# Context tokens and their inverse deviations in 128 rows instead of 124

### What does this kernel compute?

```python
def _layernorm(x, gamma, beta):
    mu = jnp.mean(x, axis=-1, keepdims=True)
    var = jnp.mean(jnp.square(x - mu), axis=-1, keepdims=True)
    return (x - mu) * jax.lax.rsqrt(var + LN_EPS) * gamma + beta
...
q_in = _layernorm(decoder_hidden, gamma, beta)
kv_in = _layernorm(encoder_output, gamma, beta)      # encoder_output = ctx_1024
q = q_in @ Wqkv[:D_MODEL].T
k = kv_in @ Wqkv[D_MODEL:2 * D_MODEL].T
v = kv_in @ Wqkv[2 * D_MODEL:].T
q, k = _rope(q, cos, sin), _rope(k, cos, sin)
attn = softmax(q @ k.T * SCALE + _temporal_bias(L_q, L_kv))
attended = attn @ v
...
x = x + _L0_xattn_ref(_layernorm(x), ctx_1024, ...)
x = x + _L0_ffn_ref(_layernorm(x), ...)              # tanh of three linear layers
x = x + _L1_xattn_ref(_layernorm(x), ctx_1024, ctx_1024, mask, ...)
x = x + _L1_ffn_ref(_layernorm(x), ...)              # two of eight experts
```

### Which lines change?

Each load of context tokens now writes all 128 partitions instead of 124. For batch 0, the host adds four empty rows to `ctx_first`. For batches 1 to 3, the context is padded to 1664 = 128 x 13 tokens and still laid with 13 consecutive tokens in a row, so that the rows from the 125th on are empty. The inverse deviations of batches 1 to 3 are computed and stored in 128 rows of 13 into a scratch tensor of 1664 values a batch; the two loads back read what they read before. The statistics instructions keep their rows.

```diff
 def load_tokens(n):
     t0, t1 = CHUNKS[n]
-    sp.dma_start(tok[0:TS, t0:t1, :].rearrange("p t d -> p (t d)"), G["ctx_first"][:, D * t0:D * t1]).then_inc(tok_in[n], 16)
+    sp.dma_start(tok[:, t0:t1, :].rearrange("p t d -> p (t d)"), G["ctx_first"][:, D * t0:D * t1]).then_inc(tok_in[n], 16)
...
 def store_rstd(b):
     sp.wait_ge(rs_ready, b + 3)
-    sp.dma_start(G["r_dram"][b].rearrange("(p t) -> p t", t=KT), rs_row[0:TS, :]).then_inc(r_out, 16)
+    sp.dma_start(G["r_dram"][b].rearrange("(p t) -> p t", t=KT), rs_row[:]).then_inc(r_out, 16)
...
-    sp.dma_start(rs_t[:], G["r_dram"][b].rearrange("(t p) -> t p", p=TS)).then_inc(rt_in, 16)
+    sp.dma_start(rs_t[:], G["r_dram"][b, 0:SKP].rearrange("(t p) -> t p", p=TS)).then_inc(rt_in, 16)
...
 def power_of_rows(b):
     pool.wait_ge(var_done, b + 3)
-    pool.tensor_tensor(rs_row[0:TS, :], rs_row[0:TS, :], power[0:TS, 0:KT], ALU.pow).then_inc(rs_ready, 1)
+    pool.tensor_tensor(rs_row[:], rs_row[:], power[:, 0:KT], ALU.pow).then_inc(rs_ready, 1)
...
 def load_token_rows(b):
     act.wait_ge(bn_done, KT * b)
-    act.dma_start(tok[0:TS].rearrange("p t d -> p (t d)"), G["ctx_rows"][b]).then_inc(tok_all_in, 16)
+    act.dma_start(tok[:].rearrange("p t d -> p (t d)"), G["ctx_rows"][b]).then_inc(tok_all_in, 16)
...
-act.dma_start(tok[0:TS, CHUNKS[2][0]:KT, :].rearrange("p t d -> p (t d)"), G["ctx_first"][:, D * CHUNKS[2][0]:]).then_inc(tok_in[2], 16)
+act.dma_start(tok[:, CHUNKS[2][0]:KT, :].rearrange("p t d -> p (t d)"), G["ctx_first"][:, D * CHUNKS[2][0]:]).then_inc(tok_in[2], 16)
...
-    dve.tensor_scalar(rs_row[0:TS, :], mv[0:TS, :, 1], EPS, None, ALU.add).then_inc(var_done, 1)
+    dve.tensor_scalar(rs_row[:], mv[:, :, 1], EPS, None, ALU.add).then_inc(var_done, 1)
...
-    rows = np.concatenate([ctx, np.zeros((NB, SKP - SK, D), ctx.dtype)], 1)
+    rows = np.concatenate([ctx, np.zeros((NB, 128 * KT - SK, D), ctx.dtype)], 1)
+    first = np.zeros((128, KT, D), ctx.dtype)
+    first[0:TS] = rows[0, 0:SKP].reshape(KT, TS, D).transpose(1, 0, 2)
...
-        "ctx_first": rows[0].reshape(KT, TS, D).transpose(1, 0, 2).reshape(TS, KT * D), "ctx_rows": rows.reshape(NB, TS, KT * D),
+        "ctx_first": first.reshape(128, KT * D), "ctx_rows": rows.reshape(NB, 128, KT * D),
...
-    G["r_dram"] = nc.dram_tensor("r_scratch", (NB, SKP), F32).ap()
+    G["r_dram"] = nc.dram_tensor("r_scratch", (NB, 128 * KT), F32).ap()
```

### What did one profiled run look like?

One profiled execution on the slowest core, in us unless ns is written; L12 is line 12 of the kernel. 1 busy time (PEld: TensorE's weight loads), 2 busy tenths in 40 slices (PEclk: granted clock), 3 DMA queues, 4 the chain that ended last, 5 costly groups with the idle time before them and its releaser, 6 DMA issues.

```text
span 615.6 us, 15308 instructions
## 1 busy us (share of the span) xinstructions
PE 521.8 (85%) x6318; PEld 262.0 (43%) x6318; DVE 279.5 (45%) x718; ACT 431.0 (70%) x492; POOL 167.4 (27%) x199
## 2 busy tenths in 40 slices
PE   7369794887888989889999999999998999999960
PEld 4144342443444555445555544444443444344330
DVE  5443841686459625575252233234353445344064
ACT  1316653675476868678878997899979888997901
POOL 4344813648356803674011000100001000000000
PEclk9578986999699999999999999999999999999976
DMA  6757873445935671358165358018512911100000
GB/s 180 156 153 206 258 234 89 119 146 178 312 108 154 201 243 41 89 189 246 30 123 124 118 127 185 29 29 179 126 38 76 207 50 38 28 2 10 2 1 12
DMA packets 51437, 74.39 MB, mean 121 GB/s; under 512 B 11026, under 2 KB 39926, under 8 KB 51362
## 3 DMA queue, kind: packets, MB, share of 16 engines
q1 hardware_dynamic: 41474, 38.31, 25.4%
q0 software_dynamic: 5632, 24.07, 11.8%
q10 hardware_dynamic: 4256, 10.99, 6.5%
HBM read 39.85 MB, written 18.83 MB: 95 GB/s over the span
## 4 chain that ended last, share of the span: by engine, by line
PE 47%; ACT 14%; DVE 11%; issue 9%; DMA 8%; POOL 7%; SPq 2%; ACTq 0%; DVEq 0%; POOLq 0%
PE ps L496 19%; ACT probs L1089 12%; PE ps L474 12%; PE ps L409 2%; DMA ctx_normed<-r_scratch 2%; PE ps L582 2%; DMA q_side<-in_far_q 2%; DMA q_side<-q_parts 2%; DMA ctx_tokens<-in_ctx_first 1%; DMA r_scratch<-rstd_rows 1%; DVE k_swapped L1374 1%; PE ps L508 1%; PE ps L399 1%; DVE k_parts L1391 1%; POOL rstd_rows L946 1%
## 5 line engine op out<-in xcount | busy, mean ns | idle before, releaser
L1089 ACT ACTIVATE probs<-ps 124x1024 f32<-124x1024 f32 (+1 forms) x416 | 398.3, 1024 | 101.8 <-PE ps L479 74.3
L496 PE MATMUL ps<-probs,values 124*9 124x256 f32 (+1 forms) x3328 | 222.6, 386 | 3.6 <-DVE out_sums L1458 2.9
L474 PE MATMUL ps<-q_side,k_side 64*124 64x256 bf16 (+1 forms) x1664 | 163.4, 292 | 32.2 <-ACT probs L1089 28.8
L474 PEld LDWEIGHTS ps<-q_side,k_side 64*124 64x124 bf16 (+1 forms) x1664 | 80.1, 132 | 137.0 <-ACT probs L1089 99.2
L496 PEld LDWEIGHTS ps<-probs,values 124*9 124x9 f32 (+1 forms) x3328 | 71.3, 90 | 91.9 <-issue 32.2
L985 POOL TENSOR_TENSOR post_rstd<-post_rstd,power 128x2 f32<-128x2 f32 x12 | 8.5, 705 | 155.0 <-DVE post_rstd L1565 94.6
L931 POOL DMA_DIRECT2D mask_q<-in_mask x16 | 8.9, 558 | 131.1 <-DVE checks L1433 111.9
L479 PE MATMUL ps<-bias_near,bias_w 64*124 64x84 bf16 (+1 forms) x416 | 42.6, 201 | 0.0
L1374 DVE SCALAR_TENSOR_TENSOR k_swapped<-ps,beta_products,k_table_sb 32x496 f32<-32x496 f32 (+2 forms) x64 | 40.4, 632 | 0.9
L1443 DVE TENSOR_REDUCE sample_max<-ps 128x8 f32<-128x512 f32 x32 | 20.5, 685 | 39.7 <-PE ps L432 39.6
L409 PE MATMUL ps<-w_centred,ctx_turned 128*124 128x256 f32 (+1 forms) x104 | 30.1, 411 | 2.7 <-DVE k_swapped L1374 1.7
(11 more groups left out here) (213 smaller groups left out, 527.1 us busy)
## 6 DMA issues: line engine op xcount, KB each, us to landing
k_side<-k_scratch SPq DMA_DIRECT2D x24, 400.2 KB, 8.5
k_side<-k_parts SPq DMA_DIRECT2D x48, 124.0 KB, 2.4
k_scratch<-k_parts POOLq DMA_DIRECT2D x16, 372.0 KB, 5.7
q_side<-q_parts SPq DMA_DIRECT2D x69, 64.0 KB, 2.8
v_scratch<-values POOLq DMA_DIRECT2D x4, 936.0 KB, 10.1
values<-v_scratch SPq DMA_DIRECT2D x4, 936.0 KB, 14.9
v_scratch<-v POOLq DMA_DIRECT2D x12, 288.0 KB, 5.2
mask_q<-in_mask POOLq DMA_DIRECT2D x8, 400.5 KB, 3.5
```

Of the source, the lines that this page charges most:

```text
L474: last = pe.matmul(ps[0:width, bank, SQ * i:SQ * (i + 1)], kst[rows, j % 2, 2 * g + i, at], qst[rows, query_slot(j, run), 2 * g + i, :], s ...
L496: last = pe.matmul(ps[32 * i:32 * i + VC, ACC + g // 2, SQ * (g % 2):SQ * (g % 2) + SQ], v[0:rows, j % 2, t, h, :], p[0:rows, u % 4, SQ * ...
L1089: act.activation(p[0:rows, u % 4, :], ps[0:rows, s:s + 2, :].rearrange("p a n -> p (a n)"), ACT.Exp)\
```

### How fast was the old version?

| | before |
|---|---|
| time, median of 3 runs | 615.89 us (615.89 to 617.36) |
| profiled execution, own time | 617.3 us |
| profiled execution, span of the trace | 615.6 us |
| TensorE matmul busy | 521.8 us (85%) |
| ScalarE busy | 431.0 us (70%) |
| VectorE busy | 279.5 us (45%) |
| GpSimd busy | 167.4 us (27%) |
| queue q1 (hardware) | 38.31 MB, 25.4% of 16 engines |
| queue q0 (software) | 24.07 MB, 11.8% |
| queue q10 (hardware) | 10.99 MB, 6.5% |
| chain that ended last | PE 47%, ACT 14%, DVE 11%, issue 9%, DMA 8%, POOL 7% |

### What was expected?

PE and ACT set the pace over most of the span, with three transfers on the chain in the first 101 us; savings of 1, 3.5 and 5.5 us make 10 us, perhaps 1 us given back: 607 us, range 600.5 to 613.0 us.

### Did it help?

New time over old: 0.9738, so faster.

| | before | changed |
|---|---|---|
| time, median (lowest to highest) | 615.96 us (615.89 to 617.36), 4 runs | 601.14 us (596.34 to 601.87), 4 runs |
| ratio, 95% interval | | 0.9738 (0.9685 to 0.979) |
| profiled execution, own time / span | 617.3 / 615.6 us | 601.28 / 599.1 us |
| TensorE matmul busy | 521.8 us | 520.1 us |
| DMA in the chain that ended last | 8% | 2% |

A forecast was written before the change was run, and what follows sets the result against it.

The forecast's parts named there:

- How the tokens are spread: Token loads: 124 rows read as four engines with 31 rows each; 128 rows expected on 16 engines with 8 each.
- the tail: End of ScalarE's 496 KB token load: some 4 us at DMA share 0.2 were to become 1 us.
- The tokens of chunk 1: Token transfer of 9.00 us in the early chain: to land about 2 us earlier, counted as 1 us.
- The first queries: Transfer of 9.71 us in the early chain: to land about 3.5 us earlier, of the 7.4 us PE waits.
- The two early terms: Start of the kernel: chunk 1's tokens, counted at 1 us, and the first queries, about 3.5 us earlier.
- The broadcast of the inverse deviations: Batch 1's 800 KB broadcast (13.68 us) beside an 806 KB token load: both to need about 6 us, saving 5.5 us.
- What was to be given back: Losses after the early gains: perhaps 1 us to GpSimd's and VectorE's fixed order.
- The other side: Rival: tokens on all 16 engines delay small query and key transfers by 2 us, giving 618 us; chance of slower 0.03.

The follow-up runs named there:

- second trace: The changed kernel run once more, unchanged, beside the kernel before: median 597.12 us against 616.66 us, ratio 0.9746; this trace spans 593.9 us.
- The two parts alone: The kernel before with 128 rows only in batch 0's token loads (608.54 us, 0.9873), or only in those of batches 1 to 3 (605.22 us, 0.9803).

### Why the time fell further than forecast

The main cause of the measured 2.6% (615.96 to 601.14 us) is that a transfer of 124 rows runs on about four of the 16 DMA engines and holds up whatever is queued behind it there. With each transfer of 128 rows issued as 124 rows and 4 rows, same bytes and same layout, the kernel took 617.48 us, as before the change (617.25 us). With 126 rows it took 596.63 us.

**How the tokens are spread.** The forecast read four engines from a DMA share of 0.2 to 0.3 at about 80 GB/s, just after ScalarE issues its tokens at 12.76 us and again in the tail. The number was right, but one of the two places was not. From 12.7 to 13.9 us ScalarE's queue, q10 (the one that carries 0.10 MB more after the change), takes 2.1% of the 16 engines; the rest of the low share, 26.2%, is SyncE's. The tail, from 24.7 to 28.4 us in the kernel before, does bear the reading (packets, MB, share of 16 engines):

```profile
q1 hardware_dynamic: 319, 0.15, 14.1%
q10 hardware_dynamic: 148, 0.18, 13.4%
```

Together that is 27.5% of 16 engines, or 4.4 of them, at 90 GB/s. The slices of full share before that tail carry 183 to 349 GB/s. The Trainium skill, page DMA: Bandwidth & Descriptors, section "Why a DMA increments its semaphore by 16 and not by 1", states that a transfer uses the largest number of engines up to 16 that divides the slowest dimension of both its sides, which makes 4 for 124 rows, 14 for 126 and 16 for 128. The tail and the times of the 124-row, 126-row and 128-row kernels agree; the counts of 14 and 16 themselves are in no row.

**The tokens of chunk 1.** This second group of batch 0's tokens was to land 2 us earlier, of which 1 us was counted. It landed 3.2 us earlier, at 8.8 us instead of 12.04 us, and the turned context beside it at 9.5 instead of 12.7 us. VectorE took only 0.6 us of that (it began at 11.43 instead of 12.06 us, and was busy until then), but ScalarE waits for both before it issues 1.5 MB of further loads, and so issued them 3.15 us earlier, at 9.61 instead of 12.76 us. That effect the forecast did not have.

**The first queries.** They were to come 3.5 us sooner of the 7.4 us that PE waited. The whole wait went. The forecast's step was to shorten only the tail of the token load, 4 us at a quarter of full use, by three quarters. In the changed kernel ScalarE's loads, issued earlier and spread wider, kept the engines full only to about 15.3 us, and ScalarE made the first part of the queries at 15.68 us; the copies that SyncE issues then landed in 2.0 us instead of 9.1. What had held them back was the bulk issued ahead of them, and that was gone, not merely shorter at its tail. The two early terms together were 4.5 us in the forecast and 8.1 us in the trace, by the start of the first score matmul (28.9 to 20.8 us). With batch 0's loads alone in 128 rows the kernel gained 8.7 us (617.25 to 608.54 us).

**The broadcast of the inverse deviations.** It was to save 5.5 us of PE's 8.0 us wait. All 8.0 us went, and more with it: from the issue of the store of these deviations to the first use of their broadcast the trace gains 9.4 us (6.6 us ahead, then 16.0 us). With the loads of batches 1 to 3 alone in 128 rows the kernel gained 12.0 us (617.25 to 605.22 us). Part of what goes beyond the wait is the clock. Before, PE stood idle from 93.5 to 101.5 us, and its granted clock fell (stretch in us, its length, PE busy and instructions, granted clock, DMA share, GB/s):

```profile
88.00:93.00 5.00, 4.16 (x60) 1.00 0.77 195
93.00:101.00 8.00, 0.47 (x6) 0.64 0.43 123
101.00:105.80 4.80, 4.26 (x36) 0.53 0.21 67
105.80:116.00 10.20, 9.06 (x106) 1.00 0.40 111
```

After the pause PE works at 0.53, that is mostly at 1.2 GHz. Sixteen value matmuls there, and the same sixteen at 2.4 GHz in a trace of the changed kernel (start, duration):

```profile
102.68 1.90 PE L496 MATMUL ps<-probs,values 124*9 124x256 f32 x16
```

```profile
145.16 1.05 PE L496 MATMUL ps<-probs,values 124*9 124x256 f32 x16
```

The matmuls from 101.53 to 105.64 us took 4.11 us; by the starts of the same five groups in the other trace they take 2.3 us at 2.4 GHz (0.32 + 0.32 + 0.98 + 0.30 + 0.37), so the slow clock cost about 1.8 us. In the kernel before with the tokens of batch 2 issued some 3 us later, which has no such pause, PE held 2.4 GHz from 92 to 116 us:

```profile
92.00:96.00 4.00, 2.73 (x39) 1.00 0.36 101
96.00:106.00 10.00, 8.86 (x98) 1.00 0.63 151
106.00:116.00 10.00, 8.88 (x138) 1.00 0.70 200
```

So the wait of 8.0 us cost about 10 us, an estimate from these rows. The Trainium skill, page TensorE: Matmul & The Clock Gate, section "Part 1: The HAM clock gate", states that "the default state is throttled, and activity releases the throttle"; the trace agrees, with 1.00 ahead of the pause, 0.64 in it and 0.53 behind it. The forecast had priced the wait without the clock. The rest of the 12.0 us lies further on. In the trace with the loads of batches 1 to 3 alone, the work from GpSimd's product for batch 2 to ScalarE's first copy of its keys took 6.1 us (151.49 to 157.59) at a granted clock of 1.00; in the kernel before it took 9.0 us (159.38 to 168.39), and PE was granted 0.69 from 157 to 168 us. Why the clock was low there is open; the first trace of the changed kernel has it too, with 0.52 from 144 to 154.4 us.

**What made the broadcast slow.** The forecast had it share the engines with 806 KB of tokens on four of them. That is only half of the cause. In the traced execution of the kernel before, the token load was issued 0.5 us ahead of the broadcast. When the 124-row kernel issued it 3 us behind the broadcast instead, the broadcast needed 5.4 us from issue to use instead of 13.8, and the median fell from 615.34 to 604.14 us (by the ratio, 0.993, the gain is some 4 us). When the 128-row kernel issued it 2.0 us ahead, the broadcast took 7.18 us and PE waited 0.5 us. Either cure is enough. The change brings both, since in its traces the broadcast also comes first, by 0.4 to 0.6 us. The store of the deviations can account for that: from its issue to the next transfer it took 5.8 to 6.0 us in 128 rows and 6.2 to 7.2 us in 124. That it decides the order in most executions is not shown, as the store in 128 rows alone left the median where it was.

**What was to be given back.** About 1 us was set aside for GpSimd's and VectorE's fixed order. In the first trace of the changed kernel 1.5 us of the early gain is lost before the store of batch 1's inverse deviations (8.1 us, then 6.6 us), and nothing afterwards (16.0 us at the broadcast, 16.5 us at the end). In its second trace next to nothing is lost (the first score matmul starts at 20.1 us and the store at 71.1 us, 8.8 and 8.7 us earlier than before), so this loss belongs to one execution, and the fixed order need not cost anything.

**The other side.** Small transfers were to stand behind tokens on all 16 engines and come later. The opposite was measured: the first queries took 2.0 us instead of 9.1.

**The sum.** The forecast was 607 us, from 4.5 us early, 5.5 us at the broadcast and 1 us given back. The trace has 8.1 us early, 9.4 us at the broadcast, 1.5 us given back and 0.5 us behind. So the mechanism was right and the sizes were not: the waits were priced as if PE would keep part of each, ScalarE's earlier issue was not seen, and the half clock behind the second wait was left out. The two parts alone multiply to 0.9678 (0.9873 x 0.9803); the changed kernel measured 0.9738 (0.9685 to 0.979) and, once more, 0.9746 (0.9649 to 0.9844), with single executions from 595.4 to 604.4 us. Some executions, then, reach the sum of the parts and some fall 5 us short. One of those short ones ran 10 us at 1.2 GHz near 150 us, where another ran at 2.4 GHz, which makes about 4 us of their distance; the other 2 us arise before 74 us and are open. The store of the inverse deviations in 128 rows adds nothing that can be measured (616.22 beside 616.66 us).

Why some executions of the kernel before take only 605 to 607 us is open. One execution at 609.83 us, with only the store in 128 rows, had the broadcast first and no wait, which would fit; no low execution of the kernel before itself was traced.

### What carries over to other kernels?

A bulk transfer whose row count has only small divisors up to 16, as 124 has 4, showed here as slices of low DMA share at a rate that did not rise, and the price was paid by the small transfers behind it and by whatever waits for their landing to issue more: pad or re-lay the rows (128, or 126 as here), even at 3% more bytes. Where a load must run on few engines, issue it behind the transfer that somebody waits for; here two steps of delay won 8.3 us at the first use of the broadcast, 11 us by the medians of all executions and some 4 us by the ratio. When PE waits and the wait's cause goes away altogether, count the whole wait and the slow clock behind it, not a share of the transfer's time.

### What did the runs show of the hardware?

The order of two issues decided 8.0 us of PE's waiting: with tokens in 124 rows issued 0.5 us ahead, the 800 KB broadcast landed in 13.7 us, and with the broadcast issued 0.6 or 3.0 us ahead, in 4.0 or 5.2 us. With tokens in 128 rows issued 2.0 us ahead it landed in 7.2 us. PE waited 8.0 us, to 101.5 us, and its granted clock from 101.0 to 105.8 us was 0.53.
